# A four-layer graph kernel on one core: set-up split by stage, own instruction orders for the first and last rounds

## The chip, the core and the metric

The kernel runs on one core of a Trainium2 chip. The core has five engines with an instruction queue each: TensorE (PE in the profile; its weight loads are PEld), VectorE (DVE), ScalarE (ACT), GpSimd (POOL) and SyncE (SP), which here only starts transfers. An engine runs its own queue strictly in order and waits on semaphores that the other engines raise. The metric is the device time of the one launch, in microseconds.

## The reference

The input is 128 graphs of 64 nodes with 256 float32 features, and one adjacency matrix for all of them. Four graph layers follow each other, each with a residual and a layer norm:

```python
x = _layernorm(x + _L0_gnn_ref(x, adj, ...))   # 4 attention heads, elu, a fifth head, elu, ffn, norm
x = _layernorm(x + _L1_gnn_ref(x, adj, ...))   # 8-head dot product attention with a mask
x = _layernorm(x + _L2_gnn_ref(x, adj, W, b))  # deg * (x Wi + b) + adj (x Wj)
x = _layernorm(x + _L3_gnn_ref(x, adj, W, a))  # attention with leaky relu, concat of result and h
```

The attention logits of the first, second and last of these attentions are sums `f1[i] + f2[j]` of two vectors that come from products of `x W` with a vector `a`; the kernel multiplies `W` by `a` once, ahead of all groups.

## The kernel before

The 8192 rows are cut into 32 groups of 256 rows (4 graphs). Each group goes through five stages: X (SP loads `xT` and the rows `x`), A (the four heads, 13 pieces of TensorE work), B (fifth head, ffn, first norm; 11 pieces), C (dot product attention, second norm; 12) and D (third and fourth layer, store; 9). Every stage is written once per engine as a generator (`heads`, `rest`, `dots`, `last`; on SP `rows`), which gives up control at `yield` between its pieces.

`pipeline` runs five groups at a time: one turn takes X of group g, A of g-1, B of g-2, C of g-3 and D of g-4. In which order an engine issues the pieces of these five stages is a string per engine, `ORDER`: `"BABBDB..."` on TensorE means a piece of B, one of A, two of B, one of D. The turns from group 4 to 31 are a loop of 28 (`Fori`). Three pieces of straight code ahead of it and four behind it fill and empty the pipeline; they use the same string and skip the letters of stages that aren't there.

A full-precision product is three matmuls of rounded halves (`mm3`, L1073 to L1075: high x high, high x low, low x high), so each weight needs a rounded high half (made by ScalarE) and a low half (VectorE: raw minus high).

Set-up makes these, ahead of everything. SP loads six raw tensors into the buffer `work`; VectorE makes 36 dot products (L791 for the heads, L795 for `w_out`, L799 for the last layer), ScalarE rounds, VectorE subtracts (L803 to L805). `work` is used by the stages too, so a second load of seven tensors (`raw_wp`, `raw_wf`, `raw_wm`) waits until the first is used up, and the group loads of SP wait until the second is. Every engine waits for the end of set-up:

```python
pe.wait_ge(set_dve, 13)
pe.wait_ge(pool_set, 10)
```

Names that come back below: in stage A, `f_nodes` and `diag` (L510) give the logits (L1103, L1105), L620 and L885 to L892 the softmax, L515 on POOL the probabilities, L1114 their transposes, L1130 the weighted rows, `share` their two halves (ACT L638, DVE L899), `w_heads` the product behind them, L652, L906, L911, L661 and L520 the elu and its two halves. B begins with `w_out`; `wh` is its result, `wh_swapped` a copy with the two graphs of a tile exchanged, made by a transfer from SP; L1183 reads it. In C, `v32x` is the same for `v` (L728), `o_hi` and `o_lo` (ACT L744, DVE L998) are the halves of the attention's result, which the last product of C reads. In D, L1329 is the adjacency product, L1339 the `w_last` product, L567 on POOL the `diag` for the logits L1085 and L1087. L851 applies a norm, L1224 transposes its result for the next stage.

Of the kernel before, what the change touches and what calls it, by code (L numbers as in the profile page):

```python
# [5 lines left out]
F32 = mybir.dt.float32  # L6
# [7 lines left out]
P = 128  # L14
NODES = 64
D = 256
# [19 lines left out]

ORDER = {
    "pe": "BABBDBCADCDCBCDACABCBDADBDAACAABBAACAACDBCCDC",
    "act": "BADCABDBCABCCAABDABABABDAADDBCDCAAAABBDAAACCACDCABCDB",
    "dve": "DCAADADBBDDDBBDACACBCBACACCCADADBAADAAABABCBDBDCDCCBCBBD",  # L40
    "pool": "ACBABDBCABADAABBC",
    "sp": "BXCBDXD",
# [90 lines left out]
def build_program(nc, io):  # L133
    groups = io["x"].shape[0] // G
    with ExitStack() as ctx:  # L135
# [77 lines left out]

        x1b = w32(T, D)
# [22 lines left out]
        held0, held1, held2 = w32(1), w32(1), w32(1)  # L237
# [3 lines left out]
        raw_wh = work[:, 0:2048].rearrange("p (h c n) -> p h c n", h=H0, c=C)  # L241
        raw_wo = work[:, 2048:4096].rearrange("p (k n) -> p k n", k=H0 * C)

        raw_wp = work[:, 0:2048].rearrange("p (k c n) -> p k c n", k=4, c=C)
        raw_wf = work[:, 2048:3072].rearrange("p (k c n) -> p k c n", k=2, c=C)
        raw_wm = work[:, 3072:4096].rearrange("p (k c n) -> p k c n", k=2, c=C)
        raw_w3 = work[:, 4096:4352].rearrange("p (c n) -> p c n", c=C)
        raw_a = work[:, 4352:6400].rearrange("p (h k n) -> p h k n", h=H0, k=2)
        raw_ao = work[:, 6400:6912].rearrange("p (k n) -> p k n", k=2)
        raw_a3 = work[:, 6912:7168].rearrange("p (k n) -> p k n", k=2)  # L250
        junk = work[:, 7168:7424]
        wide = work[:, 7500:7500 + P]
        att_f = work[:, 7424:7440].rearrange("p (c n) -> p c n", c=C)
        out_f = work[:, 7440:7456].rearrange("p (k n) -> p k n", k=H0 * C)
        last_f = work[:, 7456:7460].rearrange("p (c n) -> p c n", c=C)
        adj_i = work[:, 7640:7704].bitcast(I32)
        adjt_i = work[:, 7704:7768].bitcast(I32)
        adj_f = work[:, 7768:7832]
        tmpc = work[:, 7840:7844]
# [21 lines left out]
        q32 = sb("q32", [P, C, G], F32)  # L281
        k32 = sb("k32", [P, C, G], F32)
        v32 = sb("v32", [P, T, D], F32)
        v32x = sb("v32x", [P, T, D], F32)
# [11 lines left out]

        psum = ctx.enter_context(nc.psum_tensor("psum", [P, 8, 512], F32))
# [9 lines left out]
        raw_loaded = sem("raw_loaded")  # L307
        const_loaded = sem("const_loaded")
        pool_set = sem("pool_set")
        set_act = sem("set_act")  # L310
        set_dve = sem("set_dve")
# [89 lines left out]
        RAW0, RAW1 = 6, 7  # L401

# [4 lines left out]
        def _(sp):  # L407
            def first(*pairs):
                for dst, src in pairs:
                    sp.dma_start(dst, src).then_inc(raw_loaded, 16)  # L410

            first((raw_wh, io["w_heads"].rearrange("h (c p) n -> p h c n", p=P)),
                  (raw_wo, io["w_out"].rearrange("(k p) n -> p k n", p=P)),
                  (raw_w3, io["w3"].rearrange("(c p) n -> p c n", p=P)),
                  (raw_a, io["a_heads"].rearrange("(a h) (k n) -> a h k n", a=1, k=2).broadcast_to([P, H0, 2, D])),
                  (raw_ao, io["a_out"].rearrange("(a k n) -> a k n", a=1, k=2).broadcast_to([P, 2, D])),
                  (raw_a3, io["a3"].rearrange("(a k) n -> a k n", a=1).broadcast_to([P, 2, D3])))

            sp.wait_ge(set_act, 6)
            sp.wait_ge(set_dve, 3)  # L420
            first((raw_wp[:, 0], io["wqT"].rearrange("(c p) n -> p c n", p=P)),
                  (raw_wp[:, 1], io["wkT"].rearrange("(c p) n -> p c n", p=P)),
                  (raw_wp[:, 2], io["wvT"].rearrange("(c p) n -> p c n", p=P)),
                  (raw_wp[:, 3], io["woT"].rearrange("(c p) n -> p c n", p=P)),
                  (raw_wf[:, 0], io["w1"].rearrange("(c p) n -> p c n", p=P)),
                  (raw_wf[:, 1], io["w2"].rearrange("(c p) n -> p c n", p=P)),
                  (raw_wm, io["wmT"].rearrange("(k c p) n -> p k c n", k=2, p=P)))

            sp.wait_ge(set_act, 9)
            sp.wait_ge(set_dve, 6)  # L430
# [39 lines left out]
            pipeline(sp, ORDER['sp'], groups, rows, idle, rest, dots, last)  # L470
# [4 lines left out]
        def _(pool):  # L475
            po = nc.gpsimd
            for dst, src in ((b2_bc[:, :], row("b2").broadcast_to([P, D])),
                             (gamma_bc[:, :], row("gamma").broadcast_to([P, D])),
                             (beta_bc[:, :], row("beta").broadcast_to([P, D])),
                             (bo_bc[:, :], row("bo").broadcast_to([P, D])),  # L480
                             (degb_bc[:, :], row("bm").broadcast_to([P, D])),
                             (adj_i[0:NODES, :], io["adj"]), (adj_i[NODES:P, :], io["adj"]),
                             (adjt_i[0:NODES, :], io["adjT"]), (adjt_i[NODES:P, :], io["adjT"])):
                pool.dma_start(dst, src).then_inc(const_loaded, 16)
            for n, (dst, src) in enumerate(((b1c, "b1"), (bqc, "bq"), (bkc, "bk"), (bvc, "bv"))):
                pool.dma_start(dst[:, :], io[src]).then_inc(const_loaded, 16)

            po.memset(wide, 0.0).then_inc(pool_set, 1)
            po.memset(eye2[:, :], 0.0).then_inc(pool_set, 1)
            po.memset(same[:, :].bitcast(F32), 0.0).then_inc(pool_set, 1)  # L490
            po.memset(adj_t[:, :].bitcast(F32), 0.0).then_inc(pool_set, 1)
            pool.wait_ge(pool_set, 4)
            po.affine_select(out=wide, in_=wide, compare_op=ALU.not_equal, fill=1.0, base=0,
                             pattern=[[-1, P]], channel_multiplier=1).then_inc(pool_set, 1)
            po.affine_select(out=eye2[:, :], in_=eye2[:, :], compare_op=ALU.not_equal, fill=1.0, base=0,
# [52 lines left out]
            def dots(g, first=False):  # L548
# [10 lines left out]
                if not first:  # L559
                    RD.evacuated(pool, g - 1, 2)  # L560
# [507 lines left out]
        def _(pe):  # L1068
# [20 lines left out]
            def heads(g, first=False):  # L1089
# [46 lines left out]
                for u in (3, 4, 5, 6):  # L1136
                    RA.evacuated(pe, g, u)
# [260 lines left out]
```

## Time and profile before

| | |
|---|---|
| median of 3 runs | 1490.27 us (1487.18 to 1495.67) |
| profiled execution, its own time | 1492.89 us |
| its span, first to last instruction | 1490.2 us |
| TensorE busy in the span | 1266.1 us (85%) |
| VectorE, ScalarE, POOL busy | 1047.9, 896.5, 640.9 us |
| mean granted TensorE clock | 0.965 |

The span is one execution as the hardware profiler saw it. A busy share is a mean over stretches that differ. The stretches are read from TensorE's first `w_out` matmul of a group, with which each turn begins: group 0 at 94.9 us, group 2 (the loop's first) at 181.1, group 30 (the first behind the loop) at 1333.0, group 31 at 1378.6.

### The profile page before, as it was taken

To read this page: it belongs to the slowest core of one execution; us is meant where nothing else is said; L and a number is where in the kernel's file an instruction comes from. 1 tells how busy PE (TensorE), PEld (TensorE's weight loads), DVE (VectorE), ACT (ScalarE), POOL (GpSimd) and SP (SyncE) were. 2 spreads that over 40 slices of the span, in tenths; PEclk is the share of its full clock that TensorE was granted. 3 is DMA by queue.
4 is the path that set the end of the run, shared out by engine and by line. 5 is a ranking of instruction groups with operands and counts; after the bars stand their busy time and mean duration, and the time that the engine had idled before them with its cause. 6 is when DMAs were issued, how large, how long until landed. Compare 5 with 4: busy or idle time off the path is not lost. (4 is left out here: it accounts for less than half of the span.)

```text
span 1490.2 us, 40013 instructions
## 1 busy us (share of the span) xinstructions
PE 1266.1 (85%) x13984; PEld 1159.7 (78%) x13984; DVE 1047.9 (70%) x2620; ACT 896.5 (60%) x2794; POOL 640.9 (43%) x571
## 2 busy tenths in 40 slices
PE   0168899999999999999999999999999999998864
PEld 0057788888888888888888888888888888887753
DVE  4324667777777877777777787777777777877553
ACT  1234466666666667766666666677666666666431
POOL 2023444444554554444445455444444554553320
PEclk9998799999999999999999999999999999999875
DMA  3210011111111111111111110111111111100000
GB/s 118 84 32 29 23 39 44 44 39 33 44 37 44 32 35 44 44 44 44 37 35 44 37 44 23 44 44 44 44 44 29 43 40 41 41 26 24 24 13 16
DMA packets 68957, 59.32 MB, mean 40 GB/s; under 512 B 6625, under 2 KB 68513, under 8 KB 68801
## 3 DMA queue, kind: packets, MB, share of 16 engines
q1 hardware_dynamic: 68432, 58.22, 13.5%
q0 software_dynamic: 496, 0.73, 0.2%
q8 instruction: 17, 0.28, 0.1%
q14 instruction: 12, 0.09, 0.0%
HBM read 40.05 MB, written 8.39 MB: 33 GB/s over the span
## 5 line engine op out<-in xcount | busy, mean ns | idle before, releaser
L520 POOL TENSOR_TENSOR heads_lo<-work,heads_hi 128x512 fp32r<-128x512 f32 x128 | 170.4, 1331 | 68.1 <-ACT heads_hi L661 66.3
L851 DVE TENSOR_SCALAR work<-work 128x256 f32<-128x256 f32 x320 | 167.5, 572 | 40.0 <-ACT work L669 38.7
L1073 PE MATMUL psum<-share,w_heads_hi 128*128 128x256 f32 x512 | 150.8, 295 | 5.2 <-DVE share L899 4.0
L667 ACT ACTIVATE work<-work,eps 128x2 f32<-128x2 f32 x160 | 46.9, 293 | 177.9 <-DVE work L842 175.1
L1073 PE MATMUL psum<-w_out_hi,heads_hi 128*128 128x258 f32 x512 | 151.1, 295 | 0.9 <-DVE work L951 0.9
L1075 PE MATMUL psum<-share,w_heads_lo 128*128 128x256 f32 x512 | 145.6, 284 | 0.0
L1074 PE MATMUL psum<-share,w_heads_hi 128*128 128x256 f32 x512 | 145.3, 284 | 0.0
L1074 PE MATMUL psum<-w_out_lo,heads_hi 128*128 128x258 f32 x512 | 145.0, 283 | 0.0
L1075 PE MATMUL psum<-w_out_hi,heads_lo 128*128 128x258 f32 x512 | 144.5, 282 | 0.0
L567 POOL TENSOR_TENSOR diag<-work,eye 128x128 f32<-128x128 f32 x32 | 12.8, 399 | 287.2 <-ACT work L765 287.2
L837 DVE BATCH_NORM_STATS2 work<-work 128x6 f32<-128x256 f32 x320 | 118.9, 414 | 13.2 <-POOL work L546 11.9
L652 ACT ACTIVATE work<-psum 128x512 f32<-128x512 f32 x128 | 75.9, 593 | 61.9 <-PE psum L1075 59.1
L1073 PEld LDWEIGHTS psum<-share,w_heads_hi 128*128 128x128 f32 x512 | 98.4, 192 | 6.7 <-DVE share L899 3.7
L1074 PEld LDWEIGHTS psum<-share,w_heads_hi 128*128 128x128 f32 x512 | 98.6, 193 | 0.0
L899 DVE TENSOR_TENSOR share<-psum,share 128x512 fp32r<-128x512 f32 x128 | 87.6, 686 | 15.6 <-ACT share L638 15.4
L1075 PEld LDWEIGHTS psum<-share,w_heads_lo 128*128 128x128 f32 x512 | 98.3, 192 | 0.0
L1073 PEld LDWEIGHTS psum<-w_out_hi,heads_hi 128*128 128x128 f32 x512 | 97.1, 190 | 1.4 <-DVE work L951 1.1
L1074 PEld LDWEIGHTS psum<-w_out_lo,heads_hi 128*128 128x128 f32 x512 | 97.7, 191 | 0.0
L1075 PEld LDWEIGHTS psum<-w_out_hi,heads_lo 128*128 128x128 f32 x512 | 97.3, 190 | 0.0
L638 ACT ACTIVATE share<-psum 128x512 fp32r<-128x512 f32 x128 | 73.2, 598 | 35.9 <-PE psum L1130 35.9
L906 DVE TENSOR_SCALAR work<-work 128x512 f32<-128x512 f32 x128 | 77.5, 605 | 23.4 <-ACT work L652 22.6
L911 DVE SCALAR_TENSOR_TENSOR work<-psum,work 128x512 f32<-128x512 f32 x128 | 87.9, 686 | 2.3
(216 smaller groups left out, 4724.2 us busy)
## 6 DMA issues: line engine op xcount, KB each, us to landing
work<-x_dram SPq DMA_DIRECT2D x64, 256.0 KB, 2.8
work<-xT_dram SPq DMA_DIRECT2D x32, 256.0 KB, 2.9
x_swapped<-x_dram SPq DMA_DIRECT2D x64, 128.0 KB, 3.1
out_dram<-work SPq DMA_DIRECT2D x32, 256.0 KB, 2.2
wh_swapped<-wh SPq DMA_DIRECT2D x64, 64.0 KB, 2.0
v32x<-v SPq DMA_DIRECT2D x64, 64.0 KB, 2.1
h_swapped<-h SPq DMA_DIRECT2D x64, 32.0 KB, 1.8
work<-w_heads_dram SPq DMA_DIRECT2D x1, 1024.0 KB, 5.7
```

The source lines that it names most:

```text
L520: po.tensor_tensor(ht[1][:, C * h:C * h + C, :], hf[h % 2], ht[0][:, C * h:C * h + C, :].bitcast(F32), ALU.subtract).then_inc(ht_lo, 1)
L638: sc_.activation(zt[0][:, c, :, :].rearrange("p (q e) n -> p q e n", e=2)[:, :, e, :], RA.bank(u).rearrange("p (q n) -> p q n", q=2), ACT. ...
L652: sc_.activation(ex[n % 2], RA.bank(7 + n).rearrange("p (c n) -> p c n", c=C), ACT.Exp).then_inc(ex_ready, 1)
L667: sc_.activation(rs[:, :, 0], mv[:, :, 1], ACT.Ln, bias=eps[:, 0:1]).then_inc(safe, 1)
L837: ch.add(ve.bn_stats(st[:, t, :], src[:, t, :]))
L851: add[t](ve.tensor_scalar(dst[:, t, :], src[:, t, :], mv[:, t, 0:1], rs[:, t, 0:1], ALU.subtract, ALU.mult))
L899: RA.release(ve.tensor_tensor(low_, RA.bank(u).rearrange("p (q n) -> p q n", q=2), hi_.bitcast(F32), ALU.subtract), u)
L906: ch.add(ve.tensor_scalar(ex[n % 2], ex[n % 2], 1.0, -1.0, ALU.min, ALU.add))
L911: RA.release(ve.scalar_tensor_tensor(hf[n % 2], RA.bank(u).rearrange("p (c n) -> p c n", c=C), 0.0, ex[n % 2], ALU.max, ALU.add), u)
L1073: te.matmul(out, lhs[0], rhs[0], start=start, stop=False)
L1074: te.matmul(out, lhs[0], rhs[1], start=False, stop=False)
L1075: return te.matmul(out, lhs[1], rhs[0], start=False, stop=stop)
```

## The change

Set-up becomes a stage S of its own with pieces, and its waits are moved to the readers: one semaphore per weight in place of one count for all. There are three order tables: `HEAD` for everything ahead of the loop, `ORDER` for the loop (its strings change as well), `TAIL` for everything behind it. In `HEAD` and `TAIL` the groups of one stage follow each other as one series, so pieces of different turns may mix. The raw weights move from the front of `work` to its rear, which only C and D use, to `qkv` (which holds C's `q32`, `k32`, `v32`, `v32x`) and to `xt3`, `h3`; throw-away results of the dot products go to `pt1`. A dot product no longer waits for the one before it, only every fourth for the last four.

```diff
 ORDER = {
-    "pe": "BABBDBCADCDCBCDACABCBDADBDAACAABBAACAACDBCCDC",
+    "pe": "BABBDBCADCDCDCBACABCBDCADAABBBDAAAACCBADAACXCDC",
...
+HEAD = {
...
+    "dve": "SXSSAAASAAAASAASAAAAAAAAASABBBBAAAABBAAAASABAAABABBBBXBAABACSAABBBBAABBCACACCABCCAXXCBBBBAACAACBCABCCB",
...
+TAIL = {
...
-def pipeline(eng, order, groups, x, a, b, c, d):
-
-    take(order, X=x(0, True))
-    take(order, X=x(1), A=a(0, True))
-    take(order, X=x(2), A=a(1), B=b(0, True))
-    take(order, X=x(3), A=a(2), B=b(1), C=c(0, True))
+def series(*stages):
+
+    for n, stage in enumerate(stages):
+        if n:
+            yield
+        yield from stage
+
+
+def pipeline(eng, key, groups, setup, x, a, b, c, d):
+
+    end = groups - 1
+    take(HEAD[key], S=setup(), X=series(x(0, True), x(1), x(2), x(3)), A=series(a(0, True), a(1), a(2)),
+         B=series(b(0, True), b(1)), C=c(0, True))
     with eng.Fori(4, groups) as g:
-        take(order, X=x(g), A=a(g - 1), B=b(g - 2), C=c(g - 3), D=d(g - 4))
-    take(order, A=a(groups - 1), B=b(groups - 2), C=c(groups - 3), D=d(groups - 4))
-    take(order, B=b(groups - 1), C=c(groups - 2), D=d(groups - 3))
-    take(order, C=c(groups - 1), D=d(groups - 2))
-    take(order, D=d(groups - 1))
+        take(ORDER[key], X=x(g), A=a(g - 1), B=b(g - 2), C=c(g - 3), D=d(g - 4))
+    take(TAIL[key], A=a(end), B=series(b(end - 1), b(end)), C=series(c(end - 2), c(end - 1), c(end)),
+         D=series(d(end - 3), d(end - 2), d(end - 1), d(end)))
...
@@ SyncE
+            def setup():
+
+                sp.dma_start(raw_wh, io["w_heads"].rearrange("h (c p) n -> p h c n", p=P)).then_inc(raw_heads, 16)
+                yield
...
+                sp.wait_ge(att_dots, 16)
...
+                sp.wait_ge(heads_set, 1)
...
@@ GpSimd: the four adjacency loads first, the nine constants behind the masks
             def dots(g, first=False):
 
+                if first:
+                    pool.wait_ge(proj_set, 1)
+                    pool.wait_ge(msg_set, 1)
...
@@ VectorE: masks, then by piece
+                dve.wait_ge(raw_heads, 16)
+                dve.wait_ge(raw_att, 16)
+                dot_products(att_dots, [(raw_wh[:, h, c, :], raw_a[:, h, k, :], wa[:, c, k * H0 + h:k * H0 + h + 1])
+                                        for c in range(C) for h in range(H0) for k in range(2)], junk)
+                yield
+                dve.wait_ge(heads_rounded, 1)
+                ve.tensor_tensor(wh[1][:, :, :, :], raw_wh, wh[0][:, :, :, :].bitcast(F32),
+                                 ALU.subtract).then_inc(heads_set, 1)
+                yield
...
@@ TensorE
-            pe.wait_ge(set_dve, 13)
-            pe.wait_ge(pool_set, 10)
...
             def heads(g, first=False):
 
+                if first:
+                    pe.wait_ge(pool_set, 10)
+                    pe.wait_ge(att_dots, 16)
```

On VectorE, set-up before ran from the dot products straight into all low halves; these are its rows at the end of the dot products (ISA is one dot product or the read of its sum):

```order
L799 ISA work 128x1
L803 TENSOR_TENSOR w_heads_lo<-work,w_heads_hi 128x2048
L804 TENSOR_TENSOR w_out_lo<-work,w_out_hi 128x8x256
L805 TENSOR_TENSOR w_out_lo<-work,w_out_hi 128x8x2
L808 TENSOR_TENSOR w_ffn_lo<-work,w_ffn_hi 128x1024
```

In the changed kernel VectorE's rows at the end of the 16 dot products for the heads are these; the first group's softmax (L946 to L953) comes next, and the 16 dot products for `w_out` (into `scratch`) behind it:

```order
L828 ISA w_att 128x1
L858 TENSOR_TENSOR w_heads_lo<-work,w_heads_hi 128x2048
L946 SCALAR_TENSOR_TENSOR work<-psum,work 128x512
L950 TENSOR_REDUCE work<-work 128x8
L953 RECIPROCAL work<-work 128x8
L828 ISA pt,scratch<-qkv,xt 128x256
```

So `w_out`'s part of set-up moved from ahead of the first matmul to the middle of the first group's stage A. The second place is on TensorE in the loop, behind the `w_last` product of stage D (L1339, in the changed kernel L1418). Before, the transposes and D's logits stood between it and the heads' product:

```order
L1339 MATMUL psum<-w_last,xt 128x130 x4
L99 REGISTER_ALU
L1193 MATMUL psum<-ident,work 128x128 x4
L1085 MATMUL psum<-mask,ident 128x128
L1087 MATMUL psum<-diag,same_graph 128x128
L99 REGISTER_ALU x2
L1073 MATMUL psum<-share,w_heads_hi 128x256
```

In the changed kernel half of the heads' product follows at once, and the transposes (L1265), the ffn product and only then the logits (L1149, L1151) come behind it:

```order
L1418 MATMUL psum<-w_last,xt 128x130 x4
L120 REGISTER_ALU x2
L1136 MATMUL psum<-share,w_heads_hi 128x256
...
L120 REGISTER_ALU
L1265 MATMUL psum<-ident,work 128x128 x4
...
L1138 MATMUL psum<-att_hi,w_ffn_lo 128x256
L1149 MATMUL psum<-mask,ident 128x128
L1151 MATMUL psum<-diag,same_graph 128x128
```

The heads' product moved ahead by a transpose, two ffn tiles and the logits. The third place is on ScalarE at the end of a turn, ahead of `o_hi`. Before, both `pt` copies of C (L738) stood together, with the fourth head's exponential (the L652 behind the L661) ahead of them:

```order
L652 ACTIVATE work<-psum 128x512
L661 ACTIVATE heads_hi<-work 128x512
L652 ACTIVATE work<-psum 128x512
L738 ACTIVATE pt<-psum 128x512 x2
L661 ACTIVATE heads_hi<-work 128x512
L773 ACTIVATE pt<-psum 128x128
L744 ACTIVATE o_hi<-psum,bvc 128x256 x2
```

In the changed kernel the fourth head's exponential (L687) follows the second `pt` copy (L776), and only a rounding (L696) and D's `pt` copy (L811) lie between it and `o_hi` (L782):

```order
L776 ACTIVATE pt<-psum 128x512
L687 ACTIVATE work<-psum 128x512
L120 REGISTER_ALU
L696 ACTIVATE heads_hi<-work 128x512
L811 ACTIVATE pt<-psum 128x128
L117 REGISTER_ALU
L782 ACTIVATE o_hi<-psum,bvc 128x256
```

It moved behind the copies of `pt`, next to `o_hi`.

## Rows read from the trace of the kernel before

**Rows 1.** The page's first line.

```profile
span 1490.2 us, 40013 instructions
```

**Rows 2.** Busy time by stretch: length, each engine busy (count), granted clock, DMA.

```profile
62.80:94.90 32.10, 17.58 (x95) 14.68 (x96) 7.56 (x13) 10.29 (x35) 4.00 (x4) 1.00 0.13 38
94.90:141.30 46.40, 33.44 (x249) 29.84 (x247) 18.60 (x41) 19.77 (x63) 18.42 (x16) 0.85 0.07 21
141.30:181.10 39.80, 34.08 (x327) 30.45 (x328) 20.45 (x41) 21.89 (x65) 14.31 (x12) 0.72 0.12 34
...
592.60:633.60 41.00, 38.11 (x439) 35.16 (x438) 31.81 (x81) 27.65 (x87) 19.78 (x17) 1.00 0.14 40
1333.00:1378.60 45.60, 40.08 (x439) 36.56 (x438) 33.48 (x81) 27.50 (x87) 19.77 (x17) 0.96 0.08 20
...
1462.50:1490.20 27.70, 12.24 (x55) 9.81 (x55) 9.11 (x25) 4.95 (x16) 2.22 (x3) 0.57 0.07 21
```

**Rows 3.** Timeline of the start: start, length, engine, instruction, [idle before].

```profile
19.98 0.43 DVE L791 CUSTOM_DVE_ANT_0 work<-work 128x256 f32<-128x256 f32 x1 [19.98 <-DMA work<-a_dram]
...
27.45 0.42 DVE L795 CUSTOM_DVE_ANT_0 work<-work 128x256 f32<-128x256 f32 x1
...
59.39 0.11 DVE L811 MEMSET same_graph<- 64x64 f32 x1
...
62.79 1.84 PE L1096 MATMUL psum<-w_att,work 128*128 128x8 f32 x8 [62.79 <-DMA work<-xT_dram]
```

**Rows 4.** Transfers of the first 70 us: size, median us from issue to landing.

```profile
work<-w_out_dram SPq DMA_DIRECT2D x1, 1024.0 KB, 11.8
work<-a_heads_dram SPq DMA_DIRECT2D x1, 1024.0 KB, 12.5
...
work<-adj_dram POOLq DMA_DIRECT2D x2, 16.0 KB, 7.3
```

**Rows 5.** Timeline of VectorE and POOL, first group, and in a steady turn.

```profile
75.18 1.04 POOL L515 TENSOR_TENSOR work<-work 128x512 f32<-128x512 f32 x1 [9.03 <-DVE work L892]
...
80.87 1.29 DVE L899 TENSOR_TENSOR share<-psum,share 128x512 fp32r<-128x512 f32 x2 [5.78 <-ACT share L638]
...
90.13 0.43 DVE L906 TENSOR_SCALAR work<-work 128x512 f32<-128x512 f32 x1 [3.82 <-ACT work L652]
...
596.07 0.72 DVE L851 TENSOR_SCALAR work<-work 128x256 f32<-128x256 f32 x2
...
597.68 3.15 DVE L851 TENSOR_SCALAR work<-work 128x256 f32<-128x256 f32 x4 [0.67 <-ACT work L669]
...
598.34 1.04 POOL L510 TENSOR_TENSOR diag<-work,eye 128x512 f32<-128x512 f32 x1 [0.38 <-ACT work L614]
```

**Rows 6.** Timeline of TensorE in a steady turn.

```profile
609.05 0.40 PE L1329 MATMUL psum<-mj_hi,adj_t 128*128 128x512 f32 x1
...
609.59 0.65 PE L1114 MATMUL psum<-ident,work 128*128 128x128 f32 x4
...
614.13 0.29 PE L1183 MATMUL psum<-pt,wh 64*128 64x64 f32 x1 [0.82 <-DMA wh_swapped<-wh]
...
617.84 0.60 PE L1193 MATMUL psum<-ident,work 128*128 128x128 f32 x4
...
619.20 0.33 PE L1085 MATMUL psum<-mask,ident 128*128 128x128 f32 x1 [0.76 <-POOL diag L567]
...
632.10 0.38 PE L1073 MATMUL psum<-w_proj_hi,o_hi 128*128 128x256 f32 x1 [1.25 <-DVE o_lo L998]
```

**Rows 7.** Timeline of ScalarE and VectorE in the same turn.

```profile
609.25 0.60 ACT L728 ACTIVATE v<-psum 128x512 f32<-128x512 f32 x1
...
618.78 0.68 DVE L899 TENSOR_TENSOR share<-psum,share 128x512 fp32r<-128x512 f32 x1
...
630.29 0.84 ACT L744 ACTIVATE o_hi<-psum,bvc 128x256 fp32r<-128x256 f32 x2 [0.68 <-PE psum L1301]
```

**Rows 8.** TensorE's longest waits from 1378.6 us to the end: total, times, longest.

```profile
PE psum L1224 <- DVE work L851: 13.1, 5, 4.0
```

More of the change, by code:

```diff
@@ L236, in build_program @@
         rs2 = w32(T, 1)
-        held0, held1, held2 = w32(1), w32(1), w32(1)
         assert at[0] <= WORK, at
[L241 to L259, printed above, removed]
+        scratch = sb("scratch", [P, 344], F32)
+        wide = scratch[:, 0:128]
+        adj_i = scratch[:, 128:192].bitcast(I32)
+        adjt_i = scratch[:, 192:256].bitcast(I32)
+        adj_f = scratch[:, 256:320]
+        out_f = scratch[:, 320:336].rearrange("p (k n) -> p k n", k=H0 * C)
+        tmpc = scratch[:, 336:340]
         def rpair(name, shape):
@@ L294, in build_program @@
         pt3 = sb("pt3", [P, P], F32)
+        raw_wh = work[:, late:late + 2048].rearrange("p (h c n) -> p h c n", h=H0, c=C)
+        raw_wp = work[:, late:late + 2048].rearrange("p (k c n) -> p k c n", k=4, c=C)
+        raw_a = work[:, late + 2048:late + 4096].rearrange("p (h k n) -> p h k n", h=H0, k=2)
+        raw_wf = work[:, late + 2048:late + 3072].rearrange("p (k c n) -> p k c n", k=2, c=C)
+        raw_wm = work[:, late + 3072:late + 4096].rearrange("p (k c n) -> p k c n", k=2, c=C)
+        assert late + 4096 <= WORK
+        raw_wo = qkv[:, 0:2048].rearrange("p (k n) -> p k n", k=H0 * C)
+        raw_ao = xt3[:, :, :]
+        raw_a3 = h3[:, 0, 0:D3], h3[:, 1, 0:D3]
+        junk = [pt1[:, n // 2, n % 2 * D:n % 2 * D + D] for n in range(2 * T)]
         psum = ctx.enter_context(nc.psum_tensor("psum", [P, 8, 512], F32))
@@ L407, in _ @@
         def _(sp):
[L408 to L417, printed above, removed]
@@ L468, in last @@
                 sp.dma_start(out_rows[g], x3).then_inc(stored, 16)
-            pipeline(sp, ORDER['sp'], groups, rows, idle, rest, dots, last)
+            pipeline(sp, 'sp', groups, setup, rows, idle, rest, dots, last)
             sp.wait_ge(stored, 16 * groups)
@@ L485, in _ @@
[L485 to L494, printed above, removed]
@@ L571, in last @@
                 po.tensor_tensor(x3[:, :, D3:D], h3[:, :, 0:D3], x3[:, :, D3:D], ALU.add).then_inc(half_ready, 1)
-            pipeline(pool, ORDER['pool'], groups, idle, heads, rest, dots, last)
+            pipeline(pool, 'pool', groups, setup, idle, heads, rest, dots, last)
         @block.scalar
@@ L775, in last @@
                 inverse_std(2 * g + 2, mv2, rs2, var2_ready, safe2, rstd2_ready)
-            pipeline(act, ORDER['act'], groups, idle, heads, rest, dots, last)
+            pipeline(act, 'act', groups, setup, idle, heads, rest, dots, last)
         @block.vector
@@ L783, in _ @@
                 dve.sem_inc(bank, 1)
-            setup = Chain(dve, set_chain, 0)
-            setup.start(0)
-            dve.wait_ge(raw_loaded, 16 * RAW0)
-            for c in range(C):
-                for h in range(H0):
-                    for k in range(2):
-                        setup.link(ve.tensor_tensor_reduce(junk, raw_wh[:, h, c, :], raw_a[:, h, k, :], 1.0, 0.0,
-                                                           ALU.mult, ALU.add, att_f[:, c, k * H0 + h:k * H0 + h + 1]))
@@ L1063, in last @@
                 ch.end()
-            pipeline(dve, ORDER['dve'], groups, idle, heads, rest, dots, last)
+            pipeline(dve, 'dve', groups, setup, idle, heads, rest, dots, last)
         @block.tensor
@@ L1361, in last @@
                             RD.filled(last, 8 + t)
-            pipeline(pe, ORDER['pe'], groups, idle, heads, rest, dots, last)
+            pipeline(pe, 'pe', groups, setup, idle, heads, rest, dots, last)
 def kernel(x, adj, L0_gnn_W_heads, L0_gnn_a_heads, L0_gnn_W_out, L0_gnn_a_out, L0_gnn_w1, L0_gnn_b1, L0_gnn_w2,
```

255 lines of the change are left out of this document (168 added, 87 removed).

## The prediction

> **What bounds the kernel now.** I read the page first. Its last execution has a span of 1490.2 us [rows 1]; 2.7 us lie around it in its own time of 1492.89 us. Read the engine rows by stretch next, since the share of a busy engine over the whole span hides three different regimes [rows 2]. The reader is to see there one steady turn of the loop (41.0 us, TensorE busy 38.1, full clock): TensorE's own work sets its length. The 28 turns lie between 181.1 and 1333.0 us, 1151.9 us together. The three stretches ahead of the loop and the four behind it are another regime: TensorE works in 17.6 of 32.1 us, 33.4 of 46.4, 34.1 of 39.8; behind the loop 12.2 of 27.7 in the last stretch, at clocks down to 0.57. There one group's chain through all engines sets the time. Ahead of both stands set-up: the timeline of the start [rows 3] shows nothing on TensorE until 62.79 us.
>
> So the time is 62.8 set-up, 118.3 to the loop, 1151.9 loop, 157.2 to the end.
>
> **The change, part by part.**
>
> *Set-up split.* Before, VectorE waits until 19.98 us for the last of six transfers; then 36 dot products, three rounding steps, a second load and the masks come one after the other [rows 3]. After, the first matmul waits for `raw_wh`, `raw_a` and `xT`, the masks and 16 dot products. By the loads: the 1 MB in second place landed 11.8 us after its issue at 1.26, the one in fourth place 12.5 after 3.67 [rows 4]; `raw_a` is now second, so it lands at about 13, between 10 and 16. The adjacency transfers took 7.3 us [rows 4]; they now stand first on POOL's queue and land at about 10. The small mask steps behind them began at 59.39 before and were done ahead of the first matmul at 62.79 [rows 3], so they take some 3 us and VectorE is ready at 13 too. The 16 dot products took from 19.98 to 27.45, 7.5 us [rows 3]. First matmul: 13 + 7.5 = 20.5 against 62.8, **-42** (by the bounds of `raw_a` 17.5 to 23.5).
>
> *What set-up costs where it goes.* Three pieces of it now stand inside the first group. The 16 dot products for `w_out` stand between the reciprocal of the first group and the first `share` low half (80.87), where VectorE idled 5.8 us [rows 5]; 7.5 in place of 5.8 delays the chain by **+1.7**. The 2.3 us of `w_out_lo` stand in a wait of 3.8 us behind the second `share` pair [rows 5]: nothing. The other low halves (1.2, 2.3, 1.2 us) and ScalarE's copies stand in rounds in which VectorE is busy for 39 of 86 us [rows 2]; nothing, at worst 5 us together if each falls into the chain. `x1b` of POOL waits for the last raw weights; its reader comes some 20 us behind it, so that is covered.
>
> VectorE and POOL: the same normalisation took 0.72 us for two instructions, and 3.15 for four at a time when POOL was at work [rows 5]. So the two engines do slow each other here. The Trainium skill ("SBUF — State Buffer", section "SBUF: two separate sides") has a rule for it: a VectorE instruction with two SBUF inputs and a GpSimd instruction take a shared port pair in turn, and the later one waits whole. By that rule POOL's 1.04 us probability product [rows 5], which falls amid the dot products, would be paid by both in turn and the delay would be 2.7 in place of 1.7. I keep 1.7 in the sum, since the dot products' own row is the one that has a price.
>
> *Orders of the first rounds.* From the first group's `w_out` product to its third stage took 46.4 us, from there to the loop 39.8 [rows 2]. In the new table TensorE issues the second group's logits before the first group's second `w_out` tile (24 matmuls of 258 columns; two of 512 paced 0.54 us [rows 6], so 24 x 0.135 = 3 us). That brings the second chain 3 us forward, and the first group's last product stands behind that chain: **-4**. The stretch from 141.3 has 34.1 us of TensorE busy at clock 0.72: at full clock 25 us of work, with 14 us of waits and lost clock. The new table may give a part of this back. I take **-5**, between 0 and -12.
>
> *The loop.* The table of the loop changes as well, and 28 turns multiply it. TensorE waits three times in a turn: 0.8 us for the swapped `wh`, 0.8 for `diag` of the last stage, 1.25 for `o_lo` (in brackets in [rows 6]). (a) The adjacency product (L1329, two matmuls) moves ahead of the `v` product and the logits move behind it. The first took 0.54 to the next instruction [rows 6]; the logits have a quarter of its columns, and I estimate half its time; so `v` comes 0.3 later than 609.25 [rows 7]. The swap of `wh` stands behind `v`'s swap in SP's queue in both tables, so the first wait grows to 1.1: +0.3. (b) The logits with `diag` move behind the ffn product, so their wait goes. But the heads' product, which stood behind them, now directly follows the `w_last` product, done where the transposes (L1193) began, at 617.84 [rows 6], and waits for the last low half on VectorE. That was done at 618.78 + 0.68 = 619.46 [rows 7], and one other instruction of 512 columns (L990) goes from in front of it, priced like it at 0.6: 618.9, and with (a) 619.1. The `w_last` product ends at 618.1 with (a), so there is a new wait of 1.0. Before, 0.6 + 0.8 for transposes and wait and some 0.4 for the logits lay between 617.84 and the heads' product at 619.6; now the heads' product starts 0.5 sooner, but transposes and logits, 0.85 together, still have to come: TensorE is **+0.35** late, (a) in it. (c) The last quarter of the heads' product moves behind the second ffn product, and ScalarE has an exponential (0.6), a rounding (0.6) and a `pt` copy (0.3) between it and `o_hi`, in place of half of that. TensorE's last attention product ends 0.35 later, and the product that waits for `o_lo` follows with the same 1.8 us that lie between 630.29 and 632.10 [rows 6, 7]: nothing further. So **+0.35 a turn**, 28 times **+10**. Bounds: the small waits trade evenly (-0.3) or the wait for `o_lo` takes 0.45 more by (c) (+0.8), so -8 to +22.
>
> *The end.* 157.2 us in four stretches, of which the first and the last are shown [rows 2]. TensorE's waits for a normalised result are 13.1 us in five places of the last three [rows 8]. The new table starts the last group's `w_out` product later, behind the projections of the group before, and puts stage D of the group before beside stage C of the last one. The last stretch, D alone, stays 27.7. I take half of the 13.1: **-7**, between 0 and -20.
>
> **Sum.** -42 + 1.7 - 4 - 5 + 10 - 7 = -46.3. The span becomes 1490.2 - 46.3 = 1444, the profiled time 1446.6; the median shown (1490.27) lies 2.6 below the profiled time, so the median would be about **1444 us**. That is 3% faster; a half per cent (7.5 us) is about what a measurement of this kernel can tell from no change.
>
> **Rivals.**
>
> *The loop gets shorter.* The three waits of a turn are 2.8 us [rows 6]. If (b) removes its wait and no other takes its place, because VectorE comes to the low half sooner than I think (its POOL neighbours stand elsewhere in the new order), a turn loses 0.8: 28 x 0.8 = 22 instead of +10, so 1444 - 32 = 1412. For: VectorE's 3.15 us beside POOL [rows 5]. Against: the heads' product has nothing left between it and VectorE.
>
> *Set-up lands on the chain.* `raw_a` lands as late as 16 (3), the new pieces stretch the rounds by the 5 us above, and the new orders of the first rounds give nothing back (9), since every later piece of set-up takes what they give: 3 + 5 + 9 = 17, so 1461. For: the chain of the first group has no slack, every wait is on another engine. Against: VectorE's long idle there. That the split does nothing at all would need the first matmul to wait for `w_out` too; the waits in the code exclude it.
>
> *The loop costs more than the start gives.* One mechanism: ScalarE's order in front of `o_hi`. If the exponential of the fourth head, which waits for the last quarter of the heads' product, and the rounding behind it, which waits for VectorE, hold `o_hi` longer than my 0, the wait of 1.25 us grows every turn. It decides at (46.3 + 10) / 28 = 2.0 us a turn over before: three VectorE instructions of 0.7 queued in front would do it. At 2.4 a turn the time is 1490.3 - 56.3 + 67 = 1501. Against it: the order puts one such instruction there, not three.
>
> **How the numbers follow.** Forecast 0.64, shorter loop 0.17, set-up on the chain 0.14, costlier loop 0.05 (of it 0.02 within half a per cent). So faster 0.95, same 0.02, slower 0.03. The bounds of the forecast's terms, taken as independent, give sqrt(3² + 7² + 18² + 13²) = 24 us downwards and sqrt(3² + 7² + 12² + 7²) = 16 upwards, 1420 to 1460. To leave out no more than 2 in 10 the range takes in the two cases beside it: **1410 to 1466**.
>
> **What would show it.** The first matmul at 20.5 (17.5 to 24); VectorE's second dot products in the first group's gap and its first `share` low half 1.7 later; the first `w_out` product at 54; the loop's start at 132 instead of 181; a turn of 41.4 instead of 41.0 with no wait for L567's `diag`, one of about 1 us for a `share` low half and one of 1.1 for `wh_swapped`; 150 us behind the loop. Wrong it would be by the loop above all: each 0.1 us a turn is 2.8 us, and the order of five engines decides it. A first matmul after 30 us would show that the transfers, not VectorE, set the start.

## The result: 3.5% faster, 6 us more than forecast

| | before | changed |
|---|---|---|
| median | 1489.98 us (4 runs) | 1438.38 us (4 runs, 1437.36 to 1440.34) |
| ratio | | 0.9652, 95% interval 0.9639 to 0.9665 |
| span of the profiled execution | 1490.2 us | 1436.7 us |
| up to the loop's first `w_out` matmul | 181.1 us | 133.1 us (-48.0) |
| the loop, 28 turns | 1151.9 us | 1147.7 us (-4.3) |
| behind the loop | 157.2 us | 155.9 us (-1.3) |

The forecast was 1444, with -49.3, +10 and -7 for the last three lines. The median lies in the range and the start as a whole came as forecast, but the loop has the wrong sign, and the end gave a fifth of what was forecast.

**The start.** The stretches of the changed kernel, cut where [rows 2] cuts: from the first matmul to the first `w_out` matmul of group 0, from there to the third stage of group 0, from there to the loop, one steady turn, the first stretch behind the loop. The cut at 141.3 in [rows 2] is the start of group 0's third stage, its transposes (L1224); in the changed kernel these are L1298, first at 100.81.

```profile
18.20:51.20 33.00, 17.57 (x95) 14.73 (x96) 18.77 (x48) 13.99 (x38) 4.18 (x4) 1.00 0.33 105
51.20:100.80 49.60, 37.86 (x240) 33.97 (x239) 22.40 (x45) 27.20 (x86) 18.07 (x16) 0.76 0.09 26
100.80:133.10 32.30, 26.84 (x337) 24.14 (x336) 20.48 (x49) 17.94 (x46) 14.78 (x12) 1.00 0.15 40
625.70:666.40 40.70, 37.86 (x439) 35.32 (x439) 31.79 (x80) 27.71 (x87) 19.94 (x17) 1.00 0.14 40
1280.80:1339.30 58.50, 50.67 (x576) 45.82 (x574) 41.18 (x107) 32.73 (x101) 24.77 (x21) 0.97 0.09 25
```

Against [rows 2]: the first matmul comes 44.6 us sooner, the first group's heads take 33.0 in place of 32.1, the second stretch 49.6 in place of 46.4, the third 32.3 in place of 39.8. The clock moved between the two as well: 0.76 and 1.00, where it was 0.85 and 0.72. A second profiled execution of the changed kernel (the repeated run below) has 46.5 and 34.1 at 0.85 and 0.97. These are the rows behind the first matmul and the dot products: the landing that answers to [rows 4], and the timeline that answers to [rows 3] and to the first group in [rows 5].

```profile
work<-a_heads_dram SPq DMA_DIRECT2D x1, 1024.0 KB, 8.4
```

```profile
1.26 0.56 SPq L437 DMA_DIRECT2D work<-a_heads_dram  x1
...
9.90 0.20 DVE L838 CAST scratch<-scratch 128x64 f32<-128x64 int32 x1 [3.83 <-DMA scratch<-adjT_dram]
...
12.10 0.42 DVE L828 CUSTOM_DVE_ANT_0 pt<-work 128x256 f32<-128x256 f32 x1
...
18.19 1.84 PE L1163 MATMUL psum<-w_att,work 128*128 128x8 f32 x8 [18.19 <-DVE w_att L828]
...
30.25 0.43 DVE L828 CUSTOM_DVE_ANT_0 pt<-qkv,xt 128x256 f32<-128x256 f32 x1
...
30.82 1.05 DVE L828 CUSTOM_DVE_ANT_0 pt<-qkv,xt 128x256 f32<-128x256 f32 x1
...
30.42 1.16 POOL L539 TENSOR_TENSOR work<-work 128x512 f32<-128x512 f32 x1 [8.97 <-DVE work L953]
...
37.11 1.29 DVE L960 TENSOR_TENSOR share<-psum,share 128x512 fp32r<-128x512 f32 x2
```

`a_heads` landed at 9.7, but the masks wait for the adjacency until 9.9 and hold VectorE to 12.1; the 16 dot products then take 6.1. The second 16 lie where the forecast put them, between the reciprocal and the `share` low half, and the first group's heads take 0.9 longer.

**The loop.** TensorE's waits in the turn that begins at 625.75, which answer to [rows 6]; below it VectorE and GpSimd near the turn's start, which answer to the last rows of [rows 5].

```profile
633.52 1.02 PE L1174 MATMUL psum<-diag,same_graph 128*128 128x512 f32 x2
633.99 0.66 PE L1136 MATMUL psum<-w_msg_hi,xt 128*128 128x256 f32 x1
634.49 0.28 PE L1137 MATMUL psum<-w_msg_lo,xt 128*128 128x256 f32 x1
...
646.87 0.29 PE L1255 MATMUL psum<-pt,wh 64*128 64x64 f32 x1 [0.82 <-DMA wh_swapped<-wh]
...
651.66 0.39 PE L1136 MATMUL psum<-share,w_heads_hi 128*128 128x256 f32 x1 [0.91 <-DVE share L960]
...
663.71 0.24 PE L1432 MATMUL psum<-ident 128*128 128x4 f32 x1 [0.51 <-ACT pt L811]
...
664.91 0.39 PE L1136 MATMUL psum<-w_proj_hi,o_hi 128*128 128x256 f32 x1 [0.58 <-DVE o_lo L1061]
```

```profile
631.01 2.33 DVE L912 TENSOR_SCALAR work<-work 128x256 f32<-128x256 f32 x4 [0.67 <-ACT work L704]
633.26 0.68 DVE L1033 TENSOR_TENSOR xt<-psum,xt 128x512 fp32r<-128x512 f32 x1
...
638.51 1.31 POOL L580 TENSOR_TENSOR work<-work,bo_bc 128x512 f32<-128x512 f32 x1
```

The waits that the brackets show add up to 2.82 us, and those of before to 2.83, though the wait for `diag` is gone and one for `share` has come, as forecast. Yet the steady turn is 40.70 us against 41.04. What became shorter has no bracket. These are rows of before at the same place, the message product of stage D (its first matmul reads `xt`, whose low half VectorE makes behind the four norms of [rows 5]):

```profile
599.34 1.33 POOL L551 TENSOR_TENSOR work<-work,bo_bc 128x512 f32<-128x512 f32 x1
...
600.74 1.27 DVE L970 TENSOR_TENSOR xt<-psum,xt 128x512 fp32r<-128x512 f32 x2
...
600.39 1.02 PE L1105 MATMUL psum<-diag,same_graph 128*128 128x512 f32 x2
601.48 0.38 PE L1073 MATMUL psum<-w_msg_hi,xt 128*128 128x256 f32 x1
601.70 0.28 PE L1074 MATMUL psum<-w_msg_lo,xt 128*128 128x256 f32 x1
```

Read starts on TensorE: that of the logits, and that of the second matmul of the message product. (The first one is no measure. Where it waits for nothing its row begins while the logits still run by their modelled ends, and is then 0.66 us long in place of 0.38.) Before, the second matmul starts 1.31 us behind the logits; after, 0.97. So before TensorE waited 0.34 us more for `xt`, as much as the turn differs. But the two long matmuls ahead filled all but 0.07 us of the time up to the message product, and no idle time is shown. VectorE's low half was late because the four norms took 3.15 us [rows 5] with GpSimd's `x1b` sum (L551) beside the last; they end 0.16 behind it. In the changed order `x1b` runs 6 us later in the turn, the norms take 2.33, and the second matmul of the message product starts 8.74 us into the turn in place of 9.09.

28 turns at 0.34 would be 9.5 us, not 4.3. The rest went in turns with a lower clock: four of 41.9 to 42.1 us (one such of 42.7 before) and a longer first turn (43.5 against 42.0).

```profile
133.10:176.70 43.60, 39.44 (x440) 36.59 (x439) 30.14 (x72) 27.60 (x86) 18.82 (x17) 0.96 0.12 33
176.70:217.40 40.70, 37.82 (x439) 35.28 (x438) 31.64 (x80) 27.72 (x87) 19.90 (x17) 1.00 0.14 40
461.60:503.60 42.00, 39.47 (x440) 36.66 (x440) 31.89 (x80) 27.75 (x87) 19.94 (x17) 0.96 0.14 39
484.00:487.40 3.40, 3.40 (x23) 2.85 (x23) 1.90 (x5) 1.72 (x5) 0.00 (x0) 0.50 0.00 0
```

The turn at 461.6 has the work of the one at 176.7; at a mean granted clock of 0.96 TensorE is busy 1.65 us longer and the turn takes 1.3 more. The last line is what lowers the mean: a stretch at 0.50, that is 1.2 GHz; the rest of the turn is at 2.4.

**The end.** The longest waits of TensorE there, from 1280 us on, which answer to [rows 8]:

```profile
PE psum L1298 <- DVE work L912: 19.2, 8, 4.6
```

They grew: from 1333 us on they were 13.1 us in five places before, as in [rows 8]. The last group's `w_out` product does start later, 58.5 us behind the end of the loop in place of 45.6, but the last stretches win back only 14.2.

### The profile page after: what moved, and what is told of

Same layout as the page of the kernel before. It is cut to its first block and busy times, and to the rows that moved or that the text cites. A ratio compares the mean times of both kernels' runs of the same rounds, so it can differ in the third digit from the quotient of the medians.

```text
span 1436.7 us, 39987 instructions
## 1 busy us (share of the span) xinstructions
PE 1256.9 (87%) x13984; PEld 1162.0 (81%) x13984; DVE 1040.7 (72%) x2620; ACT 897.7 (62%) x2791; POOL 645.4 (45%) x571
## 5 line engine op out<-in xcount | busy, mean ns | idle before, releaser
L1136 PE MATMUL psum<-share,w_heads_hi 128*128 128x256 f32 x512 | 155.3, 303 | 28.8 <-DVE share L960 27.1
L561 POOL TENSOR_TENSOR att_lo<-work,att_hi 128x512 fp32r<-128x512 f32 x32 | 41.4, 1294 | 304.3 <-ACT att_hi L731 304.3
L912 DVE TENSOR_SCALAR work<-work 128x256 f32<-128x256 f32 x320 | 148.5, 512 | 36.2 <-ACT work L704 28.5
L1137 PE MATMUL psum<-share,w_heads_hi 128*128 128x256 f32 x512 | 146.3, 286 | 0.0
L687 ACT ACTIVATE work<-psum 128x512 f32<-128x512 f32 x128 | 76.4, 597 | 52.9 <-PE psum L1138 52.9
L967 DVE TENSOR_SCALAR work<-work 128x512 f32<-128x512 f32 x128 | 82.3, 643 | 33.9 <-ACT work L687 33.1
```

Of the source, the lines that this page charges most:

```text
L687: sc_.activation(ex[n % 2], RA.bank(7 + n).rearrange("p (c n) -> p c n", c=C), ACT.Exp).then_inc(ex_ready, 1)
L912: add[t](ve.tensor_scalar(dst[:, t, :], src[:, t, :], mv[:, t, 0:1], rs[:, t, 0:1], ALU.subtract, ALU.mult))
L967: ch.add(ve.tensor_scalar(ex[n % 2], ex[n % 2], 1.0, -1.0, ALU.min, ALU.add))
L1136: te.matmul(out, lhs[0], rhs[0], start=start, stop=False)
L1137: te.matmul(out, lhs[0], rhs[1], start=False, stop=False)
```

## The experiments

Theory 1: the loop's new strings make the turn shorter by moving GpSimd's `x1b` away from the norms, which releases the message product. Theory 2: other moves do it, and the norms are off the path. Runs sent together share the runs of the kernel before; its medians were 1490.07, 1491.38 and 1490.13 us.

**The loop's old strings in the changed kernel.** All five strings of `ORDER` as before, the rest as changed:

```diff
-    "pool": "ABBCABXDCBADAAABBAC",
+    "pool": "ACBABDBCABADAABBC",
... the same for pe, dve, act, sp
```

> The changed kernel with the loop's five order strings of before; first and last rounds and set-up stay new. A steady turn was 41.04 us before and is 40.70 in the changed kernel. If the loop's strings make that difference, a turn is 41.0 again and 28 turns give 5 to 10 us: 1443 to 1448 us. If the difference came from elsewhere (buffers moved, state left by the first rounds), a turn stays at 40.7 and the time at 1438.

Measured: 1450.41 us (ratio 0.9729, 0.9704 to 0.9753), slower than either case gave. The steady turn is 41.1 to 41.2. So the strings are worth 0.44 a turn, and all that is in the loop beside them costs 0.1. Of the 13.3 us between the two profiled spans 9.5 lie in the loop and 3.7 behind it. The norms and `xt` in the turn from 589.29:

```profile
594.43 3.29 DVE L912 TENSOR_SCALAR work<-work 128x256 f32<-128x256 f32 x4 [0.68 <-ACT work L704]
597.64 1.27 DVE L1033 TENSOR_TENSOR xt<-psum,xt 128x512 fp32r<-128x512 f32 x2
```

The long norms are back, and `xt` is 8.35 us into the turn in place of 7.51.

**Only GpSimd's string, in either kernel.** First the changed kernel with GpSimd's old loop string, then the kernel before with the new one:

```diff
-    "pool": "ABBCABXDCBADAAABBAC",
+    "pool": "ACBABDBCABADAABBC",
```

> The changed kernel with POOL's loop string alone as before. Theory 1: the turn is shorter because POOL's x1b product no longer stands beside VectorE's norms at the start of a turn, so VectorE's first low half comes 0.6 us sooner and TensorE's msg product, which waits for it without a visible gap, starts sooner. Then VectorE's four norms take 3.1 us again in place of 2.3, and a turn is 41.2 to 41.4: 1452 to 1458 us. Theory 2: TensorE's own new order makes the turn shorter; then POOL's string changes nothing, a turn stays within 0.1 of 40.7 and the time is 1438 to 1441.

> The kernel before with POOL's new string alone (in all turns, also the first and last). Theory 1: VectorE's four norms fall from 3.15 to 2.3 us, TensorE's msg product starts 0.6 sooner and a turn is 40.4 to 40.7: 1472 to 1480 us. Theory 2: a turn stays 41.0, 1489 to 1491 us.

Measured: 1551.68 us (1.0411, 1.0389 to 1.0433) and 1628.44 us (1.0905, 1.0862 to 1.0949). Both lie far beyond what either theory gave, so neither test tells them apart: a string that is foreign to the other four brings waits of its own, larger than the one in question. These are the longest wait on GpSimd and one of TensorE's in the first of the two (turn 44.8), from 500 to 1200 us, 16 turns: total, times, longest. The second ran at a mean clock of 0.91 when it was profiled, so its trace is not read.

```profile
POOL diag L598 <- ACT work L803: 163.4, 16, 11.0
...
PE psum L1136 <- POOL att_lo L561: 20.8, 15, 1.6
```

**One letter back.** The string of the changed kernel with `x1b`, the first C, back beside the norms:

```diff
-    "pool": "ABBCABXDCBADAAABBAC",
+    "pool": "ACBBABXDCBADAAABBAC",
```

> The changed kernel with one letter of GpSimd's loop string moved: x1b (the x1 + bo sum, third stage) goes back ahead of the second stage's two pieces, so that it runs right behind the first stage's diagonal, beside VectorE's four norms of the turn's start. Theory 1 (the turn became shorter because GpSimd's x1b no longer lies on VectorE's norms, which release the message product without a visible gap): the four norms grow from 2.33 to about 3.2 us, the message product starts 0.3 to 0.6 us later in the turn, the turn goes from 40.70 to 41.0 to 41.3, and the kernel from 1438 to 1447 to 1456 us. Theory 2 (it came from the other engines' new orders, the norms are off the path): turn 40.7 and 1438 us, within 3 us. Theory 3 (the second stage's diagonal, now 0.5 us later, is what TensorE waits for): the norms grow too, but the wait that appears is at the second stage's logits, at 641.8 in the turn from 625.75.

Measured: 1458.92 us (0.9785, 0.9772 to 0.9799), a turn of 41.35 to 41.45.

```profile
597.84 3.29 DVE L912 TENSOR_SCALAR work<-work 128x256 f32<-128x256 f32 x4 [0.67 <-ACT work L704]
601.05 1.27 DVE L1033 TENSOR_TENSOR xt<-psum,xt 128x512 fp32r<-128x512 f32 x2
...
599.66 1.32 POOL L580 TENSOR_TENSOR work<-work,bo_bc 128x512 f32<-128x512 f32 x1
...
600.33 1.02 PE L1174 MATMUL psum<-diag,same_graph 128*128 128x512 f32 x2
601.78 0.38 PE L1136 MATMUL psum<-w_msg_hi,xt 128*128 128x256 f32 x1 [0.43 <-DVE xt L1033]
602.01 0.28 PE L1137 MATMUL psum<-w_msg_lo,xt 128*128 128x256 f32 x1
```

The norms take 0.96 more, and end 0.15 behind `x1b`. The message product's second matmul starts 1.68 behind the logits, 0.71 later than in the changed kernel, and 0.43 of it now shows as a wait. The turn is 0.69 longer, so all of it reaches the turn; that is above theory 1's bound, and more than all five old strings together cost. Theory 2 falls. There is no wait at the second stage's logits, so theory 3 falls as well.

**One letter in the kernel before.** There, `x1b` behind the second stage's diagonal:

```diff
-    "pool": "ACBABDBCABADAABBC",
+    "pool": "ABCABDBCABADAABBC",
```

> The kernel before with one letter of GpSimd's loop string moved: x1b goes behind the second stage's diagonal, so it runs about 5 us later, in idle time of GpSimd, with no VectorE norm beside it. Theory 1: the four norms shrink from 3.15 to about 2.3 to 2.5 us, the message product starts up to 0.6 us earlier in the turn, and 28 turns of 41.04 become 40.5 to 40.8: 1490 becomes 1479 to 1484. Theory 2: the norms shrink but the time stays at 1490 within 3, as other waits of the turn (diag 0.76, o_lo 1.25) take up what is won.

Measured: 1486.97 us (0.9973, 0.996 to 0.9986). That is a smaller gain than theory 1 gave, and at the edge of theory 2's time. But the turn is theory 1's:

```profile
638.76 2.18 DVE L851 TENSOR_SCALAR work<-work 128x256 f32<-128x256 f32 x4 [0.67 <-ACT work L669]
640.87 0.68 DVE L970 TENSOR_TENSOR xt<-psum,xt 128x512 fp32r<-128x512 f32 x1
...
645.53 1.30 POOL L551 TENSOR_TENSOR work<-work,bo_bc 128x512 f32<-128x512 f32 x1
...
641.44 1.02 PE L1105 MATMUL psum<-diag,same_graph 128*128 128x512 f32 x2
641.89 0.68 PE L1073 MATMUL psum<-w_msg_hi,xt 128*128 128x256 f32 x1
642.41 0.28 PE L1074 MATMUL psum<-w_msg_lo,xt 128*128 128x256 f32 x1
```

The second matmul of the message product starts 0.97 behind the logits, as in the changed kernel, and a steady turn is 40.65 to 40.78: one letter gives the old kernel the new kernel's turn. The 9.5 us that 28 such turns are worth were mostly lost again: four turns of 42.2 to 42.3 us, and a first turn of 45.1 at a granted clock of 0.90. The 28 turns together took 1.5 us less than before. So it was lost to the clock and not, as theory 2 had it, to other waits of the steady turn.

**The last stage's diagonal ahead of the attention's low half.** This takes one letter of the foreign string by itself:

```diff
-    "pool": "ABBCABXDCBADAAABBAC",
+    "pool": "ABBCAXDBCBADAAABBAC",
```

> The changed kernel with one letter of GpSimd's loop string moved: the last stage's diagonal goes ahead of the attention's low half, as in the string of before. That diagonal waits for ScalarE's scores, which in the turn from 625.75 are ready at 653.4, while the low half ran at 651.77. Theory 1 (the run with GpSimd's old string lost 4 us a turn because this wait stands at the head of GpSimd's queue): the low half comes 2 us later, TensorE waits for it at the feed-forward product, and what is queued behind it comes late too: 1.6 to 4.1 us a turn, 1485 to 1552 us. Theory 2 (that loss came from x1b or from the heads' low halves): under 1 us a turn, 1438 to 1465.

Measured: 1489.64 us (0.999, 0.9978 to 1.0002); the steady turn is 42.3, and eleven turns with a granted clock of 0.96 take 43.2 to 43.7.

```profile
635.17 0.40 POOL L598 TENSOR_TENSOR diag<-work,eye 128x128 f32<-128x128 f32 x1 [11.28 <-ACT work L803]
...
636.85 0.38 PE L1136 MATMUL psum<-att_hi,w_ffn_hi 128*128 128x256 f32 x1 [1.34 <-POOL att_lo L561]
```

A piece that was ready stands behind one that waits 11.28 us, TensorE waits 1.34 for it, and the whole gain of the change is gone. By itself the letter costs 1.6 us a turn, where the foreign string lost 4.1; the rest was not taken apart.

**All set-up first.** The table for the start taken away: every engine issues its set-up pieces, then the first rounds in the loop's order.

```diff
-    take(HEAD[key], S=setup(), X=series(...), A=series(...), B=series(...), C=c(0, True))
+    take("S" * 12, S=setup())
+    take(order, X=x(0, True))
+    take(order, X=x(1), A=a(0, True))
...
```

> The changed kernel with its own interleave of the first groups taken away: every engine issues all its set-up pieces first (still split by semaphore and with the raw weights in the later stages' buffers), and then the first rounds in the order of the loop. Theory 1 (the placement between the first groups is what wins): TensorE's first matmul still near 18, since only the dots of a_heads release it, but the first group's work on VectorE and ScalarE stands behind all the set-up, about 30 us of it, as before the change; the loop starts at 155 to 180 instead of 133, and the time is 1460 to 1485. Theory 2 (the split by semaphore and the earlier transfers do it, the placement little): loop start at 133 to 142, time 1438 to 1447.

Measured: 1459.37 us (0.9789, 0.9774 to 0.9804).

```profile
22.34 0.52 SPq L462 DMA_DIRECT2D work<-xT_dram  x1
...
28.22 0.99 PE L1167 MATMUL psum<-w_att,work 128*128 128x8 f32 x4 [28.22 <-DMA work<-xT_dram]
```

```profile
62.10:149.50 87.40, 66.22 (x575) 60.00 (x574) 40.52 (x82) 41.76 (x128) 32.19 (x27) 0.80 0.09 27
```

The loop starts at 149.5 in place of 133.1, between the bounds of the two theories. So of the 48 us won at the start, 16.4 come from the placement and 31.6 from what stays without it: waits by weight, the transfers in the new buffers, and dot products that no longer wait for each other; these were not separated. The first matmul, at 28.22, was not near 18 as expected: it waits for the `xT` transfer, which SP issues at 22.34 behind all loads of weights, and at 1.88 in the changed kernel. The first `w_out` product comes at 62.1 in place of 51.2, so 10.9 of the 16.4 are there by then, and 5.5 come behind it.

**The end as turns.** The table for the end taken away, four turns of the loop's new order in its place:

```diff
-    take(TAIL[key], A=a(end), B=series(b(end - 1), b(end)), ...)
+    take(order, A=a(end), B=b(end - 1), C=c(end - 2), D=d(end - 3))
+    take(order, B=b(end), C=c(end - 1), D=d(end - 2))
...
```

> The changed kernel with the stretch behind the loop issued as before, four turns of the loop's (new) strings, in place of its own table. As the prediction had it, the own table is worth 7 us: 1445 us. By the two traces it is worth 1.3 us (157.2 against 155.9): 1439 to 1440.

Measured: 1436.2 us (0.9635, 0.9614 to 0.9655). Since that is close to the changed kernel, both ran once more on one chip:

> The changed kernel with its end as four turns of the loop's order, once more, beside the changed kernel on the same chip: 1 to 3 us faster than it if the table for the end is worse than the loop's own order, equal to it within 1.5 us if the first difference was chance.

> The changed kernel once more, on the chip of the two others: 1438 within 3, with a steady turn of 40.70 us; whether the four or five turns of 41.9 to 42.1 with a granted clock of 0.96 come at the same places again is what this look is for.

Measured: 1436.02 us (0.9638, 0.9619 to 0.9656) and 1440.64 us (0.9668, 0.9648 to 0.9688). The intervals overlap, but on the one chip all five runs as turns (1433.85 to 1437.40) lie below all five with the table (1438.68 to 1442.70), and the traces say where: from the first `w_out` matmul behind the loop to the end it is 152.2 and 151.5 us as turns, and 155.9 and 158.1 with the table. The table for the end gains nothing over the loop's new order, and by these four traces loses 4 to 7 us. The slower turns came again in the repeated run of the changed kernel, five of 41.8 to 42.0 us: the same four turns of the loop as before (the 9th, 14th, 18th and 23rd), and the last one.

**A version that beats both.** Four letters moved in the kernel whose end runs as turns, towards the wait for `share` (0.91 above):

```diff
-    "pe": "BABBDBCADCDCDCBACABCBDCADAABBBDAAAACCBADAACXCDC",
+    "pe": "BABBDBCADCDCDCBACABCDBCADBAABBDAAAACCBADAACXCDC",
-    "dve": "DCAXADDADDBBDBBDACACBCBAACCCCAADBDAAABABADACBDBDCDCCBACBBD",
+    "dve": "DCAXADDADDBBDBBDACACBBAACCCCCAADBDAAABABADACBDBDCDCCBACBBD",
-    "act": "BADXBBCADCACACBABDABABBDAAADBCADABDBACADCAACCAADCABADCB",
+    "act": "BADXBBCADCACACBABDABADBBAAADBCADABDBACADCAACCAADCABADCB",
```

> Four letters moved in the loop's strings of the kernel whose end runs as four turns, to shorten the wait for a share low half (0.91 us ahead of the heads product in the turn from 625.75): on TensorE the last stage's transposes go into the 0.82 us wait for the DMA of wh_swapped, and the transposes of the attention go ahead of the heads product; ScalarE empties the former at once; VectorE's first softmax subtraction goes behind the two share low halves. Theory A (the waits of the trace of the changed kernel are worth their length, since the chain through share is what sets the turn there): 0.5 to 0.85 us a turn, 1410 to 1423 us. Theory B (what is won is lost again to the chain through ScalarE's softmax and the last stage's diagonal, which come 0.3 us later): 1432 to 1442.

Measured: 1422.48 us (1419.80 to 1423.45; ratio to the kernel before 0.9541, 0.9522 to 0.9561), 13.5 under its control on the same chip and 18 under the changed kernel. TensorE's waits in its turn from 621.85:

```profile
643.02 0.29 PE L1258 MATMUL psum<-pt,wh 64*128 64x64 f32 x1 [0.24 <-DMA wh_swapped<-wh]
...
647.39 0.39 PE L1139 MATMUL psum<-share,w_heads_hi 128*128 128x256 f32 x1 [0.47 <-DVE share L963]
...
652.50 0.39 PE L1139 MATMUL psum<-share,w_heads_hi 128*128 128x256 f32 x1 [0.21 <-DVE work L975]
```

The time is at the edge of theory A, but not by its sum. The two waits fell by 1.0 us together, and the turn by only 0.15, to 40.55: a new wait stands at 652.50 (VectorE's elu, behind the softmax). Of the 11.4 us between the two profiled spans (1431.9 and 1420.5) only 4 are the steady turn. 6.6 are turns that keep the full clock: all 27 behind the first take 40.52 to 40.61, where the control has five of 41.9 to 42.1. Why this order keeps the full clock is not shown. One thing points at the wait for `wh_swapped`. In every other execution read here the stretches at 1.2 GHz inside the loop begin 22 to 24 us into a turn (484.0 above is 22.4), shortly behind that wait, which takes 0.7 to 0.8 us and ends at 21 to 22. This version shortens it to 0.24 and has no such stretch behind its first turn. No run changed that wait alone, and not every turn with the full wait has such a stretch.

## Why the prediction was right and where it was wrong

*First matmul, -42:* measured -44.6. The two durations in it were too long: the transfer landed 8.4 us after its issue and not 11.8, and 16 dot products took 6.1 and not 7.5. What held VectorE to 12.1 was the masks behind the adjacency; the sum had them done no later than the transfer.

*`w_out` dot products, +1.7:* measured +0.9. They fill the gap as forecast, but 16 took 6.9 us. One of them took 1.05 us in place of 0.43, beside GpSimd's L539. The Trainium skill ("SBUF — State Buffer", "SBUF: two separate sides") says that such a pair is served one after the other, the second waiting in full. The trace agrees: the dot product is 0.62 us longer and ends 0.29 behind L539. The 2.7 that the forecast worked out by this rule was too long because the dot products were.

*Orders of the first rounds, -4 and -5:* +3.2 and -7.5, and 0.1 and -5.7 in the second execution. The -4 failed as a step. The second group's heads' product did come 3.0 us sooner behind the first `w_out` product (24.3 in place of 27.3), as forecast; but the first group's third stage came no sooner by it, in either execution. The second term lies in its bounds. The two executions differ in their granted clock, so what of it is the order and what the clock stays open. With the two above, the start's errors cancel: -48.0 against -49.3. That the total fits is luck.

*The loop, +0.35 a turn, +10:* this is the step that failed, in its sign: -4.3, though within its bounds. Its parts (a) and (b) counted TensorE's bracketed waits and the pieces between them. The diag wait went and a wait of 0.91 for `share` came (1.0 forecast), but the one for `wh_swapped` did not grow (0.82). What the sum left out is the unbracketed wait for `xt` at the message product, 0.34 us a turn before, and the move of `x1b` that ends it. The forecast had the row for it, the norms of 3.15 us beside GpSimd [rows 5], but took it to bear on set-up and on the rival. The single letter in the kernel before gave the whole 0.34 a turn, and the single letter back took 0.69; for the loop that settles it. The rival of the shorter loop named the right cause, VectorE's neighbours on GpSimd, at the wrong low half (`share`, not `xt`), and gave it 22 us; 9.5 came, half of them given back in turns with a lower clock.

*(c), nothing further:* the wait for `o_lo` went from 1.25 to 0.58 and one of 0.51 for `pt` came ahead of it. Even, as forecast.

*The end, -7:* -1.3, within its bounds. The half of TensorE's waits that was to go did not go; they became longer. The loop's new order alone would have given 5 to 6 (157.2 to 152.2 and 151.5), and the table for the end loses most of it.

So the median was met within 6 us partly by luck: an error of 14 in the loop, one of 6 the other way in the end, and at the start one of 7 in the first rounds that three others take back.

## What to carry to other kernels

Measure a wait on TensorE from start to start, against the same pair elsewhere, and take the second matmul behind the wait rather than the first: a wait that ends while the long matmuls ahead are still in flight has no bracket, and here it was worth 0.34 us a turn. Where a string of one engine is changed, ask for every piece what runs beside it on the engine that shares its memory port, and what stands behind it in its queue while it waits; one letter cost 0.69 or 1.6 us a turn. Check an order table for the ends against simply repeating the loop's order.

## What the runs showed of the hardware

VectorE's norms (`TENSOR_SCALAR` from SBUF to SBUF) do not slow down beside GpSimd in proportion; they end when GpSimd's instruction ends. The last norm ends 0.16, 0.15 and 0.15 us behind `x1b` in three kernels (before, one letter back, old strings). The section of the Trainium skill named above has that as an exclusive lock for whole instructions, and the runs agree. Not every instruction of VectorE takes part: two `BATCH_NORM_STATS2` on the same tiles took 0.74 us together beside a GpSimd sum in the kernel before, and a pair at 661.95 of the changed one, with GpSimd idle, takes the same.

```profile
592.56 0.74 DVE L837 BATCH_NORM_STATS2 work<-work 128x6 f32<-128x256 f32 x2
...
592.72 1.29 POOL L541 TENSOR_TENSOR work<-work,gamma_bc 128x512 f32<-128x512 f32 x1 [0.75 <-DVE work L851]
```

A single turn at a granted clock of 0.96 in the middle of a steady loop costs 0.9 to 1.6 us. In one profiled execution each, there was one with a turn of 41.04 us, two with 41.1 to 41.2, four to six with 40.7, five with 41.4, eleven with 42.3, five with 44.8 and none with 40.55; so it is not the turn's length alone that brings them.
